# Taking a graph's quantile sums out of PSUM one group earlier on VectorE

### What does this kernel compute?

```python
def _weighted_nanquantile_agg(x, valid):
    vals = jnp.where(valid[..., None], x[:, None, :, :], big)
    sv = jnp.sort(vals, axis=2)
    m = valid.sum(-1)
    agg = jnp.zeros_like(x)
    for tau, wt in zip([0.25, 0.5, 0.75], [0.25, 0.5, 0.25]):
        pos = jnp.clip(tau * (mf - 1.0), 0.0)
        lo, hi = floor(pos), ceil(pos)
        frac = (pos - lo)[..., None]
        agg = agg + wt * (gather(lo) * (1.0 - frac) + gather(hi) * frac)
    return jnp.where((m > 0)[..., None], agg, 0.0)
```

### What was edited?

VectorE calls `keep(g - 1, ...)` after shift and clip of the third group (r == 2) of graph g, instead of the fourth (r == 3). The semaphores and the counts that each engine waits for stay as they are.

```diff
                         shift(G, r, p)
                         if not (first(g) and r == 0):
                             clip(G - 1, (r - 1) % GROUPS)
-                        if r == 3 and not first(g):
+                        if r == 2 and not first(g):
                             keep(g - 1, 1 - p)
             pair_loop(dve, body)
```

### Where does the old version spend its time?

One profiled execution on the slowest core, in us unless ns is written; L12 is line 12 of the kernel. 1 busy time (PEld: TensorE's weight loads), 2 busy tenths in 40 slices (PEclk: granted clock), 3 DMA queues, 4 the chain that ended last, 5 costly groups with the idle time before them and its releaser, 6 DMA issues. The chain is left out here.

```text
span 3724.4 us, 104297 instructions
## 1 busy us (share of the span) xinstructions
PE 2678.7 (72%) x39008; PEld 1870.5 (50%) x39008; DVE 2828.7 (76%) x4112; ACT 2170.2 (58%) x2510; POOL 384.1 (10%) x452
## 2 busy tenths in 40 slices
PE   5667999999999976510001888888888888886564
PEld 2334666666666654410000666666666666665231
DVE  9666999999999923648887877777878777786335
ACT  5676888888888810040000877777777777773111
POOL 5000111111111120222111000000000000001000
PEclk8888999999999955555555887877878778787676
DMA  4685444444444310000000000000000000001000
GB/s 125 181 211 133 98 98 98 98 98 97 98 97 97 88 69 2 0 0 13 11 9 4 7 5 5 5 4 5 5 5 4 5 4 5 4 5 47 5 0 23
DMA packets 365764, 173.84 MB, mean 47 GB/s; under 512 B 313073, under 2 KB 354866, under 8 KB 365106
## 3 DMA queue, kind: packets, MB, share of 16 engines
q1 hardware_dynamic: 365714, 173.17, 18.6%
HBM read 72.31 MB, written 42.99 MB: 31 GB/s over the span
## 5 line engine op out<-in xcount | busy, mean ns | idle before, releaser
L490 DVE TENSOR_SCALAR cmps<-bank 128x1024 bf16<-128x1024 f32 x768 | 940.6, 1225 | 82.9 <-PE bank L534 43.0
L534 PE MATMUL bank<-home,still 128*128 128x512 bf16 x3072 | 915.3, 379 | 23.8 <-DMA home<-u_rows 22.5
L472 ACT ACTIVATE cmps<-bank 128x1024 bf16<-128x1024 f32 x768 | 787.3, 1025 | 200.5 <-PE bank L534 200.1
L1093 DVE TENSOR_TENSOR q_clips<-q_clips,q_apart 128x4096 bf16<-128x4096 bf16 x256 | 586.0, 2289 | 250.1 <-ACT q_clips L1061 249.8
L1061 ACT CAST q_clips<-q_cnt 128x1024 bf16<-128x1024 f32 x512 | 524.3, 1024 | 310.8 <-PE q_cnt L1148 310.2
L510 PEld LDWEIGHTS red<-one_v,cmps 128*128 128x128 bf16 x12288 | 527.2, 96 | 352.2 <-issue 1.4
L1056 ACT ACTIVATE q_above<-q_diff,q_tiny 128x1024 bf16<-128x1024 f32 x512 | 582.5, 1138 | 28.3 <-PE q_diff L1133 28.3
L1161 PEld LDWEIGHTS q_aggp<-gaps,q_clips 128*128 128x128 bf16 x16384 | 517.0, 100 | 160.1 <-issue 95.0
L510 PE MATMUL red<-one_v,cmps 128*128 128x4 bf16 x12288 | 526.3, 165 | 0.6 <-DVE cmps L490 0.3
L1161 PE MATMUL q_aggp<-gaps,q_clips 128*128 (+1 forms) x16384 | 512.3, 166 | 2.7 <-DVE q_clips L1099 2.6
L1099 DVE TENSOR_SCALAR q_clips<-q_clips 128x6144 bf16<-128x6144 bf16 x256 | 448.8, 1753 | 0.0
(11 more groups left out here) (254 smaller groups left out, 2771.5 us busy)
## 6 DMA issues: line engine op xcount, KB each, us to landing
still<-away SPq DMA_DIRECT2D x128, 384.0 KB
still<-v_rows SPq DMA_DIRECT2D x128, 144.0 KB
weights<-wstage SPq DMA_DIRECT2D x16, 768.0 KB, 6.0
one_v<-weights SPq DMA_DIRECT2D x64, 192.0 KB, 2.8
u_rows<-ustage SPq DMA_DIRECT2D x16, 576.0 KB, 5.3
v_rows<-vstage SPq DMA_DIRECT2D x16, 576.0 KB, 7.2
home<-u_rows SPq DMA_DIRECT2D x256, 36.0 KB
home<-in_adjT SPq DMA_DIRECT2D x2, 4096.0 KB, 16.3
```

The costliest lines, as they stand in the source:

```text
L472: act.activation(cmps[:, n % CMPS].rearrange("p l (h j) -> p h l j", h=2), bank[:, n % RING], ACT.Sign).then_inc(signed, 1)
L490: dve.tensor_scalar(cmps[:, n % CMPS].rearrange("p l (h j) -> p h l j", h=2), bank[:, n % RING], 0.0, None, ALU.is_gt).then_inc(compared, 1)
L534: last = pe.matmul(bank[:, n % RING, half], still[0:DEPTH[half], p, half, n], moving[0:DEPTH[half], half, c, :, b], start=True, stop=True)
L1093: dve.tensor_tensor(out=group[:, 0:3:2], in0=centre, in1=apart[:, p].unsqueeze(2).broadcast_to([P, 2, 16, P]), op=ALU.add).then_inc(shifte ...
```

### How long did it take before?

| What | Value |
|---|---|
| Time, median of three | 3728.84 us |
| Profiled execution: time, span | 3726.9 us, 3724.4 us |
| Busy in the span: TensorE, VectorE, ScalarE | 72%, 76%, 58% |
| First and last `keep` (L1104) start | 2081.1 us, 3373.4 us |
| `keep` (L1104), median of 64 | 351 ns |
| TensorE (matmul) idle before L1140 until `keep` is done, 62 times | 191.5 us |
| VectorE idle before `shift` (L1093) until ScalarE's copy, 2100 to 3380 us | 241.6 us |
| Starts of two shifts with VectorE busy between them | 2528.44 us, 2532.32 us |
| 2500 to 2700 us: TensorE, VectorE, ScalarE busy | 168.98, 158.27, 153.36 us |
| Granted TensorE clock in that stretch | 0.80 |

### Did it help?

The edit saved 6.9% of the run time.

With the sums taken out behind the third group the kernel takes 3467.28 us, the median of four runs (3464.17 to 3484.23), against 3729.36 us before: a ratio of 0.9306, with a 95% interval of 0.9278 to 0.9333, or 262 us less. (The ratio is estimated from the single runs and is not the quotient of the two medians, which is 0.9297.)

A forecast was written before the change was run, and what follows sets the result against it. The prediction took TensorE's stop for the sums to bound the quantile stage, and VectorE next. From 3729 us, 62 x (20.55 - 16.8) = 232 us saved gives about 3497 us; predicted 3500 us, between 3465 and 3560.

The forecast's parts named there:

- Main cause: Quantile stage, L1140: TensorE stands still 3.10 us per 20.55 us graph for sums VectorE takes out late; granted clock then 0.50.
- The sums are ready one group earlier: Quantile stage: TensorE finishes the sums in unit 5, while VectorE still has 4.04 us of third-group shift and clip.
- The stop vanishes, and the low clock with it: Quantile stage: TensorE's wait for the sums vanishes at 62 of 64 graph starts, with most of the low clock.
- VectorE bounds the stage next: Quantile stage: VectorE's shifts, clips, position writes and sums total 17.1 us per graph, about 16.4 us back to back.
- TensorE takes 1.92 us per unit at full clock: Quantile stage: TensorE needs 8 x 1.92 + 0.25 = 15.6 us per graph at full clock.
- The wait read off it: Quantile stage after the change: TensorE waits about 1 us per graph for VectorE's clips, spread thinner than before.
- The size: Whole kernel: 62 x (20.55 - 16.8) = 232 us saved; predicted 3500 us, between 3465 and 3560.
- Two terms: Quantile stage: a graph takes 20.55 us before the change and 16.8 us after, allowing a little low clock.
- The other side: Quantile stage: VectorE waits 0.5 us per graph for unready sums, TensorE at half clock; 3760 us. Slower by over 0.2%: 2%.

### Why was the prediction right, and which step was not?

**Main cause.** TensorE's stop at the start of each graph, with the low clock behind it, is the whole of it. Before it may write the degree sums of a graph, TensorE needs the quantile sums of two graphs earlier out of the PSUM buffer. The old order let that happen only behind the last shift of the graph between and the clip after it, 3.10 us after TensorE ran out of work. With the new order kept and TensorE made to wait for that last clip again, the kernel took 3729.06 us against 3730.47 us before (0.9991, 0.9961 to 1.0021): all 262 us of the gain were lost. It holds.

**The sums are ready one group earlier.** A graph is worked through in eight units, two to a group. It was argued that TensorE ends the sums of the graph before in unit 5, while VectorE still has 4.04 us of shift and clip to do for the third group. It holds: VectorE never waited for them inside the loop, and the only such wait, 2.0 us, is at the very last graph, as before. On the other side there is little to spare: in 31 graph starts of 2100 to 3100 us TensorE's weight load for the degree sums still waited for VectorE's sums, by 9.8 us in all, though its matmul no longer did.

**The stop vanishes, and the low clock with it.** Both were forecast. TensorE's matmul wait for the sums went from 147.5 us per 1000 us to nothing, and the granted clock (the share of TensorE's full speed that it was allowed) from 2100 to 3000 us rose from 0.80 to 0.94. Their shares: with 50 matmuls put ahead of the wait in the kernel before, so that TensorE stayed busy while it waited, most graphs (38 of 62) took 18.88 us, or up to 0.1 us more, instead of 20.72 us on average. (Ten of the others took 24 to 25 us, with a gap whose cause stays open; twelve took 19.65 to 20.63 us.) So about 1.8 us of the 4.2 us gained per graph come from the clock, and 18.88 - 16.53 = 2.4 us from the wait itself. The second is less than the 3.10 us of the stop, because VectorE becomes the bound before all of it is collected: with VectorE's clip made lighter as well, a graph took 15.41 us, 3.5 us below 18.88 us. With the stop only shortened, to 1.39 us, by taking the sums out ahead of the last clip instead of behind it, the low clock stayed (0.77) and the kernel took 3647.65 us. The strong part of the gain came from ending the stop, not from trimming it. In the kernel before, the granted clock was 0.50 from 2915 to 2920 us and 1.00 from 2905 to 2910 us, and the same eight counting matmuls take 1.01 us at the lower level and 0.61 us at the upper one. The Trainium skill (TensorE: Matmul & The Clock Gate, What's actually happening) has two states for the engine's clock gate, half and full rate, 1.2 and 2.4 GHz. The trace agrees, with those two values of the granted clock.

**VectorE bounds the stage next, at about 16.4 us of work.** It holds, and closely: most graphs take 16.38 us, VectorE is busy for 886.33 of 900 us, and with only two of the three copies clipped, 1220 instead of 1753 ns per clip, a graph fell to 15.41 us and the kernel to 3396.64 us.

**TensorE takes 1.92 us per unit at full clock, 15.6 us per graph.** This step was wrong. The 1.92 us that I read off TensorE's timeline is ScalarE's pace, its sign and its copy for each unit. Even in the kernel before, ScalarE and VectorE were busy for all of 5 us at full clock, and TensorE for 4.70 us (the second number behind the length is its weight loads):

```profile
2905.00:2910.00 5.00, 4.70 (x120) 4.03 (x119) 5.00 (x4) 5.00 (x6) 0.00 (x0) 1.00 0.05 10
```

With VectorE lightened, ScalarE was busy for all of 900 us and a unit took 15.41 / 8 = 1.93 us, while TensorE's records covered 848 of 900 us at a granted clock of 1.00, or about 14.5 us per graph instead of 15.6 us. The sum did not suffer, since VectorE lies above both. The wait read off it missed too: TensorE was to wait about 1 us per graph for clips, and measured were 15.2 us in 1000 us, about 0.25 us per graph. In all it was idle for 900 - 865.42 = 34.6 us of 900 us, about 0.6 us per graph.

**The size.** Forecast were 3500 us, 3465 to 3560; the 3467.28 us measured lie only 2.3 us above the lower end, and two of the four runs (3464.17 and 3464.38 us) lie below it. The mechanism was right, but that the median fell inside the range is in part luck. Two terms were too cautious. I put a graph before at the 20.55 us read off one pair of starts, where the average is 20.72 us: 62 x 0.17 = 11 us. And I put a graph after at 16.8 us, allowing for low clock, where it is 16.53 us: 62 x 0.27 = 17 us. The low clock did appear, and not seldom: in 26 of the 62 graphs, from `keep` to `keep`, some row of eight counting matmuls took 0.9 us or more. But only 9 graphs took longer than 16.4 us, most of them by 17.08 - 16.38 = 0.70 us. The rest hides behind VectorE's own work.

**The other side.** The strongest way to a slower kernel was that VectorE would wait for sums not yet complete, to 3760 us. Nothing of it happened.

### What carries over to other kernels?

When an engine stops once per round for a buffer, find what its release stands behind in the releasing engine's order. Here a 0.35 us instruction stood behind 4 us of work that it had nothing to do with, and one group earlier its input was ready as well. Count the slow matmuls behind such a stop into its price, and take the next bound from the engine whose work adds up to the round, with start-to-start times where instructions follow without a gap; do not take an engine's pace between waits for its own speed.

### What did the runs show of the hardware?

- The low clock is not in proportion to the stop. With TensorE idle for 3.1 us once per graph the granted clock averaged 0.80 over 2100 to 3000 us, with 1.4 us it averaged 0.77. In the changed kernel, which waits for a clip for 0.46 us at most inside the loop up to 3000 us, 52 rows of eight counting matmuls still took 0.9 us or more, against 199 in the kernel before. Some of them stand behind such a wait (timeline of TensorE, 2601 to 2622 us):

```profile
2602.58 1.14 PE L1161 MATMUL q_aggp<-gaps,q_clips 128*128 x32 [0.45 <-DVE q_clips L1099]
2603.68 1.01 PE L1148 MATMUL q_cnt<-negV,q_above 128*128 x8
...
2608.96 1.01 PE L1148 MATMUL q_cnt<-negV,q_above 128*128 x8
...
2611.62 0.62 PE L1148 MATMUL q_cnt<-negV,q_above 128*128 x8 [0.19 <-issue]
```

  A wait of 0.43 us that ended at 2553.44 us was followed by no slow row up to the next one at 2569.82 us, so a wait of this length is not shown to be the cause.

- Matmuls that serve nothing can pay for themselves: with 50 more of them per graph, 2.96 us of work in a stop that was there anyway, the kernel took 3687.01 us against 3730.47 us (0.9877, 0.9816 to 0.9937).
- More matmuls written out in the loop can come with a price of their own. With those 50, about one graph in six took 24 to 25 us, with a gap of TensorE of up to 5.5 us that no wait explains, and instruction loads rose from 0.52 to 2.03 MB. What connects the two was not tried.
